# Cross-attention taken by pairs of heads: one product for two heads' rotary queries, rotated by an exchange product, high and low halves stacked in one operand

**Profile.** One profiled execution on the slowest core, in us unless ns is written; L12 is line 12 of the kernel. 1 busy time (PEld: TensorE's weight loads), 2 busy tenths in 40 slices (PEclk: granted clock), 3 DMA queues, 4 the chain that ended last, 5 costly groups with the idle time before them and its releaser, 6 DMA issues. The chain is left out here.

```text
span 3326.4 us, 64821 instructions
## 1 busy us (share of the span) xinstructions
PE 3102.9 (93%) x22252; PEld 2908.0 (87%) x22252; DVE 2132.9 (64%) x7109; ACT 1585.6 (48%) x4443; POOL 559.5 (17%) x606
## 2 busy tenths in 40 slices
PE   5999999999999994999999999999999997898498
PEld 5999999999999993999999999999999996786497
DVE  5666666666666664677777777777777775676133
ACT  4544545545454553555454545455555544342254
POOL 1000000000000000222222222222222221003566
PEclk8999999999999997999999999999999998598799
DMA  3000000000000005000000000000000003312466
GB/s 130 20 19 19 19 19 25 32 19 19 19 19 19 19 19 169 1 25 25 25 25 25 25 25 25 7 18 25 25 25 25 25 25 116 125 44 82 149 156 155
DMA packets 86431, 148.77 MB, mean 45 GB/s; under 512 B 9934, under 2 KB 23630, under 8 KB 85888
## 3 DMA queue, kind: packets, MB, share of 16 engines
q1 hardware_dynamic: 76240, 131.46, 11.3%
q0 software_dynamic: 10160, 16.93, 2.4%
HBM read 96.96 MB, written 60.70 MB: 47 GB/s over the span
## 5 line engine op out<-in xcount | busy, mean ns | idle before, releaser
L1112 POOL TENSOR_TENSOR b_qr_lo<-b_tq,b_qr_hi 128x256 fp32r<-128x256 f32 x258 | 190.1, 737 | 1105.7 <-ACT b_qr_hi L880 1105.7
L894 ACT ACTIVATE b_pt_hi<-b_t_ps 128x512 fp32r<-128x512 f32 x256 | 153.3, 599 | 322.0 <-PE b_t_ps L1213 321.1
L996 DVE CUSTOM_DVE_ANT_0 b_pr<-b_s_ps,b_mask 128x256 f32<-128x256 f32 x514 | 197.7, 422 | 157.0 <-PE b_s_ps L95 150.6
L888 ACT ACTIVATE b_pr<-b_pr,b_top 128x256 f32<-128x256 f32 x514 | 257.5, 502 | 7.5 <-DVE b_top L996 6.2
L320 ACT ACTIVATE a_pr<-a_pr,a_top 128x128 f32<-128x128 f32 x257 | 103.4, 402 | 291.2 <-DVE a_top L406 291.2
L486 POOL TENSOR_TENSOR a_res<-a_res,a_bp 128x512 f32<-128x512 f32 x32 | 40.8, 1299 | 1112.2 <-DMA a_res<-in_x 1112.2
L988 DVE TENSOR_TENSOR b_q_lo<-b_qa_ps,b_q_hi 128x256 fp32r<-128x256 f32 x258 | 109.5, 424 | 158.1 <-ACT b_q_hi L882 158.1
L1007 DVE TENSOR_SCALAR b_pr<-b_pr,b_rinv 128x256 f32<-128x256 f32 x514 | 203.7, 438 | 9.1
L898 ACT ACTIVATE b_z_hi<-b_z_ps 128x256 fp32r<-128x256 f32 x256 | 98.6, 385 | 230.3 <-PE b_z_ps L95 228.7
L95 PE MATMUL a_o_ps<-a_wp_hi,a_y_lo 128*128 128x512 f32 x512 | 202.6, 396 | 0.0
L95 PE MATMUL b_o_ps<-b_wvo_hi,b_z_lo 128*128 128x512 f32 x512 | 201.7, 394 | 0.0
(11 more groups left out here) (366 smaller groups left out, 11621.3 us busy)
## 6 DMA issues: line engine op xcount, KB each, us to landing
e_xin<-xg SPq DMA_DIRECT2D x8, 1300.0 KB, 9.9
xg<-s_zeros SPq DMA_DIRECT2D x7, 1300.0 KB, 15.9
a_xin<-in_x SPq DMA_DIRECT2D x17, 512.0 KB, 3.5
b_xin<-x SPq DMA_DIRECT2D x17, 512.0 KB, 3.6
b_ctr<-in_ctx_t SPq DMA_DIRECT2D x17, 512.0 KB, 4.5
a_res<-in_x SPq DMA_DIRECT2D x16, 512.0 KB, 4.3
x<-a_res SPq DMA_DIRECT2D x16, 512.0 KB, 2.7
b_res<-x SPq DMA_DIRECT2D x16, 512.0 KB, 5.5
```

What stands on the lines that cost most here:

```text
L888: last = act.activation(pr[n][:, t, :], pr[n][:, t, :], ACT.Exp, bias=top[n][:, t:t + 1], scale=-1.0, accum_out=rsum[n][:, t:t + 1])
L894: act.activation(pt[0][:].rearrange("p k t -> p (k t)"), t_ps[:], ACT.Copy).then_inc(pt_hi, 1)
L996: last = v.tensor_tensor_reduce(out=pr[n][:, t, :], in0=s_ps[:, t * S:(t + 1) * S], in1=mask[:, t, :], scale=-scale, scalar=3e38, op0=ALU.add,
L1112: g.tensor_tensor(qr[h % 2][1][:], tq[h % 2][:], qr[h % 2][0][:].bitcast(F32), ALU.subtract).then_inc(qr_lo, 1)
```

**Timings so far.**

| | before |
|---|---|
| time, median of 3 | 3340.86 us |
| profiled execution | 3328.25 us, span 3326.4 us |
| TensorE (PE) busy | 3102.9 us, 93% |
| VectorE (DVE) busy | 2132.9 us, 64% |
| ScalarE (ACT) busy | 1585.6 us, 48% |
| GpSimd (POOL) busy | 559.5 us, 17% |
| 1500 to 1580 us, inside cross-attention | PE 78.42, DVE 56.62, ACT 40.60, POOL 17.56 of 80 us, granted clock 1.00 |

**Task.**

```python
kv_c = kv @ W_kvc
q_c = q @ W_dq
q_nope = (q_c @ W_uq).reshape(b, lq, H, HD).transpose(0, 2, 1, 3)
q_rope = (q_c @ W_qr).reshape(b, lq, H, R).transpose(0, 2, 1, 3)
k_nope = (kv_c @ W_uk).reshape(b, lk, H, HD)
v = (kv_c @ W_uv).reshape(b, lk, H, HD)
k_rope = kv_c @ W_kr
q_rope = _rope(q_rope, lq)   # [x1*cos - x2*sin, x1*sin + x2*cos]
k_rope = _rope(k_rope, lk)
scores = (einsum('bhqd,bkhd->bhqk', q_nope, k_nope) + einsum('bhqr,bkr->bhqk', q_rope, k_rope)) * scale
scores = where(good, scores, NEG)   # good: seg_id - 8 <= key <= seg_id
out = einsum('bhqk,bkhd->bqhd', softmax(scores), v).reshape(b, lq, H * HD)
return out @ W_o
```

**Patch.** Heads are taken in pairs. One product of five parts gives the plain rotary queries of two heads (64 rows each). ScalarE writes them out twice, as a high half and as a whole, GpSimd writes the low half, and a product with a permutation matrix (`swap`) exchanges the halves of each query. VectorE multiplies the exchanged queries by sines, GpSimd the plain ones by cosines, and adds. Of the rotated query of a head, the high half goes to 64 rows of one operand (`qr`) and the low half to the other 64, so that the scores take two rotary products for three. Queries, probabilities and mixes of two heads stand side by side, and their PSUM banks are read out 512 columns wide, the mix is made in products of 512 columns, and the order of all four engines is written anew. The rotary weights are kept once. Weights and tiles:

```diff
...
-        wr = stacked("wr")
...
+        wr = stacked("wr", H * R)
...
-                for copy in range(2):
-                    plain.append((r_qr[:, c, :].rearrange("p (h r) -> p h r", r=R), rows,
-                                  *[doubled(a, copy) for a in (hi, hi_lo, lo)]))
+            for c, part in enumerate(chunks(wr, slice(0, H * R))):
+                plain.append((r_qr[:, c, :], *part))
...
-            q = [parts(f"q{n}", [P, S]) for n in range(2)]
-            qr = [parts(f"qr{n}", [P, S]) for n in range(2)]
-            tq = [sb(f"tq{n}", [P, S]) for n in range(2)]
+            q = parts("q", [P, 2, S])
+            qr = [sb(f"qr{n}", [P, S], F32R) for n in range(2)]
+            qp = parts("qp", [P, S])
+            qplain, qcos, qsin, qrot = (sb(n, [P, S]) for n in ("qplain", "qcos", "qsin", "qrot"))
             pr = [sb(f"pr{n}", [P, ST, S]) for n in range(2)]
...
-            pt, z = parts("pt", [P, ST, S]), parts("z", [P, S])
+            pt, z = parts("pt", [P, ST, 2, S]), parts("z", [P, 2, S])
...
```

ScalarE:

```diff
+                def plain_rope(pair, j):
+                    act.wait_ge(qr_mm, pair.done(j))
+                    act.activation(qp[0][:], qr_ps[:, 0:S], ACT.Copy)
+                    act.activation(qplain[:], qr_ps[:, 0:S], ACT.Copy).then_inc(qr_out, 1)
+                def rope(pair, j):
+                    act.wait_ge(qr_rot, pair.done(j))
+                    for n in range(2):
+                        rows = slice(n * R, (n + 1) * R)
+                        act.activation(qr[n][rows, :], qrot[rows, :], ACT.Copy).then_inc(qr_hi, 1)
+                def query(pair, j):
+                    act.wait_ge(qa_mm, pair.done(j))
+                    act.activation(flat(q[0]), qa_ps[:], ACT.Copy).then_inc(qa_hi, 1)
...
                 def probs_t(unit, h):
                     act.wait_ge(t_mm, unit.done(h))
...
+                    act.activation(pt[0][:, :, h % 2, :], t_ps[:].rearrange("p (k t) -> p k t", k=ST),
+                                   ACT.Copy).then_inc(pt_hi, 1)
+                def mixed(pair, j):
+                    act.wait_ge(z_mm, pair.done(j))
+                    act.activation(flat(z[0]), z_ps[:], ACT.Copy).then_inc(z_hi, 1)
...
                 with act.Fori(0, B) as i:
                     val = Values(act, i)
...
+                    unit, pair, nxt = Unit(val), Pair(val), Batch(val, 1)
+                    for j in range(1, HP - 1):
+                        a, b = 2 * j, 2 * j + 1
+                        mixed(pair, j - 1)
+                        plain_rope(pair, j + 1)
+                        exps(unit, b)
+                        query(pair, j + 1)
+                        probs_t(unit, a)
+                        rope(pair, j + 1)
+                        if a == CONTEXT_AT:
                             context(nxt)
+                        probs_t(unit, b)
+                        exps(unit, a + 2)
...
```

VectorE:

```diff
+                def rotated(pair, j):
+                    v.wait_ge(swap_mm, pair.done(j))
+                    v.tensor_tensor(qsin[:], qr_ps[:, S:2 * S], ksin[:], ALU.mult).then_inc(sin_done, 1)
+                def rope(unit, a):
+                    for n in range(2):
+                        rows, other = slice(n * R, (n + 1) * R), slice((1 - n) * R, (2 - n) * R)
+                        v.wait_ge(qr_hi, unit.done(a + n))
+                        v.tensor_tensor(qr[n][other, :], qrot[rows, :], qr[n][rows, :].bitcast(F32),
+                                        ALU.subtract).then_inc(qr_lo, 1)
+                def query(pair, j):
+                    v.wait_ge(qa_hi, pair.done(j))
+                    v.tensor_tensor(flat(q[1]), qa_ps[:], flat(q[0]).bitcast(F32), ALU.subtract).then_inc(qa_lo, 1)
...
                 with v.Fori(0, B) as i:
                     val = Values(v, i)
...
+                    unit, pair, now, nxt = Unit(val), Pair(val), Batch(val, 0), Batch(val, 1)
+                    def norm_piece(h):
+                        if 0 <= h - NORM_AT < LayerNorm.PIECES:
+                            return next_norm.piece(h - NORM_AT)
+                    last, next_norm = None, None
+                    for j in range(1, HP - 1):
+                        a, b = 2 * j, 2 * j + 1
+                        mixed(pair, j - 1)
+                        masked(unit, b)
+                        rotated(pair, j + 1)
+                        normalize(unit, b)
+                        query(pair, j + 1)
+                        probs_t(unit, a)
+                        rope(unit, a + 2)
+                        if b == NORM_AT:
                             next_norm = norm(nxt)
...
+                        last = norm_piece(b) or last
+                        probs_t(unit, b)
+                        last = norm_piece(b + 1) or last
+                        masked(unit, a + 2)
+                        normalize(unit, a + 2)
...
```

GpSimd:

```diff
+                def rotated(pair, j):
+                    g.wait_ge(qr_out, pair.done(j))
+                    g.tensor_tensor(qp[1][:], qplain[:], qp[0][:].bitcast(F32), ALU.subtract).then_inc(qp_lo, 1)
+                    g.tensor_tensor(qcos[:], qplain[:], kcos[:], ALU.mult).then_inc(cos_done, 1)
+                    g.wait_ge(cos_done, pair.done(j))
+                    g.wait_ge(sin_done, pair.done(j))
+                    g.tensor_tensor(qrot[:], qcos[:], qsin[:], ALU.add).then_inc(qr_rot, 1)
...
```

TensorE:

```diff
+                def from_latent(bank, w, head, done):
+                    cols = slice(head * L, (head + 1) * L)
+                    product(pe, bank, (w[0][:, 0, cols], w[1][:, cols]), [a[:, 0, :] for a in qc], True, False)
+                    pe.matmul(bank, w[0][:, 1, cols], qc[0][:, 1, :], start=False, stop=False)
+                    last = pe.matmul(bank, w[0][:, 1, cols], qc[1][:, 1, :], start=False, stop=True)
+                    if done is not None:
+                        last.then_inc(done, 1)
+                def rope(pair, j):
+                    pe.wait_ge(sin_done, pair.done(j - 1))
+                    from_latent(qr_ps[:, 0:S], wr, j % HP, qr_mm)
+                def swapped(pair, j):
+                    pe.wait_ge(qp_lo, pair.done(j))
+                    pe.matmul(qr_ps[:, S:2 * S], swap[:], qp[0][:], start=True, stop=False)
+                    pe.matmul(qr_ps[:, S:2 * S], swap[:], qp[1][:], start=False, stop=True).then_inc(swap_mm, 1)
+                def query(pair, j, n):
+                    if n == 0:
+                        pe.wait_ge(qa_lo, pair.done(j - 1))
+                    from_latent(qa_ps[:, n * S:(n + 1) * S], wa, 2 * (j % HP) + n, qa_mm if n else None)
+                def scores(unit, pair, h):
                     n = h % 2
                     pe.wait_ge(s_masked, unit.done(h - 1))
-                    pe.wait_ge(qa_lo, unit.done(h))
+                    pe.wait_ge(qa_lo, pair.done(h // 2))
                     pe.wait_ge(qr_lo, unit.done(h))
                     for t in range(ST):
                         rows = slice(t * P, (t + 1) * P)
...
+                        bank = s_ps[:, t * S:(t + 1) * S]
+                        product(pe, bank, [w[:, n, rows] for w in q], [w[:] for w in kt], True, False)
+                        pe.matmul(bank, qr[n][:, rows], kr[0][:], start=False, stop=False)
+                        last = pe.matmul(bank, qr[n][:, rows], kr[1][:], start=False, stop=True)
                     last.then_inc(s_mm, 1)
...
+                def mixed(pair, unit, j):
+                    pe.wait_ge(z_lo, pair.done(j - 1))
+                    pe.wait_ge(pt_lo, unit.done(2 * j + 1))
                     for k in range(ST):
...
+                        last = product(pe, z_ps[:], [w[:, k, :] for w in kn],
+                                       [w[:, k, :, :].rearrange("p h t -> p (h t)") for w in pt], k == 0, k == ST - 1)
                     last.then_inc(z_mm, 1)
...
+                def projected(pair, h, tiles):
+                    pe.wait_ge(z_lo, pair.done(h // 2))
+                    for t in tiles:
+                        last = product(pe, o_ps[t][:], [w[:, h % 2, t * P:(t + 1) * P] for w in z],
+                                       [w[:, h, :] for w in wvo], h == 0, h == H - 1)
+                    if tiles[-1] == ST - 1:
+                        last.then_inc(o_mm, 1)
...
                 with pe.Fori(0, B) as i:
                     val = Values(pe, i)
...
+                    unit, pair, now, nxt = Unit(val), Pair(val), Batch(val, 0), Batch(val, 1)
+                    for j in range(1, HP - 1):
+                        a, b = 2 * j, 2 * j + 1
+                        rope(pair, j + 1)
+                        scores(unit, pair, b)
+                        query(pair, j + 1, 0)
+                        query(pair, j + 1, 1)
+                        swapped(pair, j + 1)
+                        probs_t(unit, a)
+                        if j == 1:
                             pe.wait_ge(out_ready, now.done(1, SEED))
...
```

(188 more changed lines are left out.)

123 lines of the change are left out of this document (39 added, 84 removed).

**Predicted.** VectorE's order was to bound the loop at 10.8 us a pair instead of TensorE's 10.26 us: 53 us lost, plus 24 us at batch edges, minus a few for smaller weight copies, giving 3415 us, range 3330 to 3490.

**Effect.** Slower: a run takes 0.70% more time than it did.

The changed kernel takes 3362.49 us (median of 5, 3356.91 to 3364.81); the kernel before, beside it, 3337.12 us. The ratio is 1.0070, with a 95% interval of 1.0052 to 1.0087: slower by 25 us, where 3415 us had been forecast.

The account below looks back on a forecast made before the run.

Parts of the forecast that it names:

- the ring: Loop over head pairs: VectorE's order closes a chain, 10.8 us with handovers; 96 pairs lose about 0.55 us each, 53 us.
- the forecast's sum: Cross-attention, per pair: seven products fewer at 0.118 us each, so TensorE alone would need 9.43 us, not 10.26 us.
- The batch edge: At 16 batch edges the rotation crosses four engines before scores start: 1.5 us each beyond TensorE's saving, 24 us.
- handovers: In the ring: handovers left out of the bare 10.32 us, estimated to add 0.5 us.
- The normalization of each head: On VectorE in the ring: reciprocal and normalizing take 1.16 us of each head's 2.99 us.
- fewer weight copies: At the start: smaller weight copies save a few us.
- The other side that the forecast named: Cross-attention: ring hides behind TensorE, 128 pairs at 9.43 us give 106 us back, 3235 us; chance of faster 0.20.

Follow-up runs that it names:

- both moves of order: Changed kernel with the norm's pieces moved into VectorE's wait for the even head's exponentials and the first low half ahead of the queries' low half: 3310.71 us, ratio 0.9914.

**Why the change made the kernel slower, and why by less than forecast.**

**The main cause, as forecast: the loop is no longer bound by TensorE but by a closed chain through VectorE's order of work, called the ring here.** One turn of the loop handles a pair of heads, an even and an odd one. The change takes seven products of 256 columns off TensorE for each pair, at 0.118 us each, so that by the forecast's sum TensorE alone would need 9.43 us for a pair that took 10.26 us. But in the new order TensorE may transpose the odd head only after VectorE has written the low half of the even head's probabilities. This stands behind both heads' softmax and two evictions (results read out of PSUM), and the next scores stand behind the transposes. The pair takes 10.62 us, 0.36 us more than before. TensorE's wait before those transposes rose from 0.2 to 95.6 us. With 0.59 us of useless work put into that gap in every turn, the wait fell by 57.7 us and the stage ended at the same time to 0.3 us; in the kernel before, with two score products of each head left out, the time fell by 58 us, from 3335.89 to 3277.58 us. And with the two heads' low halves and the norm's pieces in another order on VectorE and ScalarE, with no instruction more or less, the changed kernel takes 3310.71 us: 52 us less than it does, and 0.9914 of the kernel before.

**A part of the chain that the forecast did not see: GpSimd.** The change gives GpSimd three operations for each pair where it had two, and in the new order its sum for the rotation, with the masks and the split of the context behind it, falls on VectorE's normalization of the odd head. The two normalizing instructions of a head take 0.62 us together with GpSimd idle and 1.06 us on average with GpSimd at work. With GpSimd's product by cosines and its sum left out, the odd head's normalization takes 0.62 us in every turn, the turn 10.13 us instead of 10.62 us, and the kernel 3322.71 us, 40 us less and below the kernel before (ratio 0.9963). In each of the first five turns of a batch the turn became shorter by what its normalization did, to 0.01 us. So the ring without this is 0.13 us shorter than the old pair; the work on GpSimd turned a small gain into a loss. The Trainium skill, page "SBUF — State Buffer", section "Who interferes with whom", says that VectorE and GpSimd share a pair of SBUF ports and that a `tensor_scalar` in a two-port mode and a GpSimd operation lock each other out. The trace agrees for the normalization, 0.62 us against 1.06 us, though no run shows in which mode it ran; the low-half evictions, which read one operand from PSUM, stayed at 0.68 us beside GpSimd, which agrees with that section as well.

**The mis-sized terms.** The forecast was 3415 us, 74 to 78 us up; the measured step is 25 us. The mechanism was right, and two terms of its sum were too large.
- The batch edge, where the loop over pairs of one batch ends and the next batch starts, was put at 1.5 us lost a batch, 24 us, because the rotation crosses four engines there; it was an estimate from no row. It is the term that failed most: everything in a batch outside the first five of the loop's six turns is 0.4 us shorter, 6 us in all. TensorE's saved work on the three pairs there, 2.5 us by the same price, would pay for a longer chain, but that this is the reason is not shown. TensorE waited only 7.6 us in the whole stage for GpSimd's part of the rotation.
- The ring was put at 10.32 us bare and 10.8 us with handovers, 0.55 us more than the old pair. It measured 10.62 us, 0.36 us more: 29 us over those five turns of 16 batches, where 53 us had been forecast for all six. The normalization of each head had been taken at 0.97 us from a row of the kernel before in which GpSimd happened to work at the same time. The even head's takes 0.62 us and the odd head's 0.91 to 1.29 us, 1.10 us in the mean; the two together are 0.22 us shorter than forecast, as much as the ring's sum missed by (10.82 us for 10.62 us). That one row came within 0.11 us of the mean of two so different heads, 0.86 us, was luck.
- The first batch, which the forecast left out, takes about 8 us more than the batches' own growth. The few microseconds expected from fewer weight copies do not show: the stage's first transposes start at 1320.5 us, before at 1319.4 us.

**The other side that the forecast named**, a chain hidden behind TensorE and 106 us back, would have needed 9.43 us a pair. With both moves of order the pair takes 10.0 us, and TensorE is idle for only 0.19 us of it, where the changed kernel leaves 0.79 us of 10.62 us. What is left, about 9.8 us in both, is TensorE's own time by the profile's modelled ends, so 9.43 us was probably out of reach by shortening the ring alone. Whether a second bank for the transposes or another place for GpSimd's work brings more was not tried.

**What to carry to other kernels.**

When a change takes work from the engine that bounds and also rewrites the order, price the new order as a ring: follow one in-order engine around the loop until it comes back to its own wait, and compare that sum with what is left on the bounding engine. Take each duration in the ring from rows with the same neighbours that it will have, and look above all at what GpSimd does beside VectorE's SBUF work. If the freed engine then shows gaps, put dummy work into them: if the time stays, stop shortening that engine and move instructions on the one that it waits for into that one's own waits.

**What the runs showed of the hardware.**

In the changed kernel the same two fp32 instructions of VectorE from SBUF to SBUF took 0.62 us (163 heads) when GpSimd was idle and 1.06 us on average (96 heads, 0.79 to 1.29 us) when GpSimd worked during most of them. GpSimd's sum stayed at 0.74 us beside them, while its split of the context took 0.79 us beside them (64 times) and 0.72 us away from them (4 times). In the kernel before, the same pair shows 0.62 us (113 heads) and 0.93 us (144 heads), so its normalizations were also stretched, but in turns in which TensorE had no idle time. VectorE's evictions of 512 columns from PSUM took 0.68 us with and without GpSimd at work.
